# Three residual biases as accumulating DMA transfers in place of matmuls and of adds on GpSimd

## Chip, cores, metric

One core of one Trainium2 chip. The time is that of one execution of the program on the device in microseconds (us); the median of several runs is given. In texts and rows PE is TensorE, DVE is VectorE, ACT is ScalarE, POOL is GpSimd and SP is SyncE, which here only issues transfers.

## What is computed

Two layers on x, 8 batches of 512 rows of 512 columns, with a context of 77 rows. Each layer is a cross attention and a feed-forward block, each behind a layer norm without weights, each added to x:

```python
x = x + _L0_xattn_ref(_layernorm(x, axis=-1), ctx_1024, mask_BxS2_ik0, q_w, q_b, k_w, k_b, v_w, v_b)   # 16 heads of 32
x = x + _L0_ffn_ref(_layernorm(x, axis=-1), packed_weight, weight_scale, bias)     # ternary weights, x rounded to 8 bits; + bias
x = x + _L1_xattn_ref(_layernorm(x, axis=-1), ctx_1024, Wq, bq, Wk, bk, Wv, bv, Wo, bo)   # 16 heads of 64; "... bqhd,hde->bqe" + bo
x = x + _L1_ffn_ref(_layernorm(x, axis=-1), w_freq_real, w_freq_imag, bias)        # ifft(fft(x) @ w).real + bias
```

Three of the biases are vectors of 512 added to every row of the residual x: that of the first FFN (`bf0`), that of the second attention's output projection (`bo`), and that of the second FFN (`bf1`). They are what the change is about.

## The kernel before

x stays in SBUF as f32, one batch as 128 partitions x 4 tiles x 512 columns (`xs(b)`, in the tiles x1 and xr by batch). Products are taken as three matmuls of fp16 high and low parts (`products`, L322 to L327). The FFT block is one 512 x 512 matrix `m`, made in the prologue.

The work is a software pipeline over batches. `SLOTS` is a list of iterations of 18 slots, and every engine walks the same list in its own order of steps; tables by slot say what is done there: `FILLS` (which PSUM bank PE fills), `UNITS` (which eighth of an attention's softmax is worked on), `APPLY`, `LOWER` and `BIAS` (layer norm rows and biases), with `OWN_...` tables for the first and last iterations. Iteration i works on batch i in the first attention ("X") and the first FFN ("X f"), and on batch i-1 and i-2 in the second attention ("Y"), its output projection ("Z out") and the second FFN ("Z f").

A layer norm is named by (j, pair): stage j = 0 ahead of the first attention, 1 ahead of the first FFN, 2 ahead of the second attention, 3 ahead of the second FFN; pair 0 or 2 says which two of the four tiles. Its rows are made by ACT (`ln_apply`, L1169), by POOL as f32 (`rows`, L1001) and by DVE (`rows_low`, L1440), and SP turns them with a transposing DMA (`turn_rows`, L726). A unit of softmax goes through DVE (maxima), ACT (exp, L1144), DVE (sums), POOL (`normalise`, L986), ACT (high part, L1157), DVE or POOL (low part, L1520 or L991), and SP's transpose of the probabilities into `prT` (L710), which PE reads in the products with the values (L1728 for "Y").

How the three biases get into x before the change:

- `bf0`: POOL adds it to x in place, a pair of tiles at a time, at the slots of `BIAS` (10 for pair 0, 14 for pair 2), once the layer norm's rows have been read out of x (`add_bias`, L1004 to L1012; two `tensor_tensor` of 128 x 512). DVE's `add_to` for "X f" waits for it (`biased`).
- `bo` and `bf1`: each is split into three bf16 parts that lie in rows 0, 64 and 96 of a table (`added_row` on POOL, L940 to L952), and one more matmul per bank, with the stationary operand `pick` (whose three rows hold the inverse of the bank's scale), adds them in PSUM: L1754 at the end of `output` ("Z out"), L1776 at the end of `ffn1` ("Z f"). `add_to` (L1452 to L1457) then scales the bank and adds it to x.

Of the kernel before, what the change touches and what calls it, by code (L numbers as in the profile page):

```python
# [177 lines left out]
OWN_HEADWISE = {0: {("X", 0), ("X", 6), ("Y", 6), ("X", 2), ("Y", 1), ("X", 4), ("Y", 4), ("X", 7), ("Y", 3)},  # L178
# [3 lines left out]
OWN_LOW = {0: {("Y", 0), ("X", 6), ("X", 5), ("X", 1), ("Y", 1), ("X", 7)},  # L182
           1: {("Y", 0), ("Y", 2), ("X", 5), ("X", 1), ("Y", 1), ("X", 7)},
           6: {("Y", 0), ("X", 6), ("X", 5), ("X", 1), ("Y", 1), ("X", 7)}, 7: {("Y", 0), ("X", 1), ("Y", 1), ("X", 7), ("Y", 3)}}
# [134 lines left out]
BIASED = {e: n for n, e in enumerate(sum((listed(BIAS, g) for g in range(len(SLOTS))), []))}  # L319
# [10 lines left out]
def program(nc, x, ctxT, mask, wq0, bq0, wk0, bk0, wv0, bv0, packed, wscale, bf0,  # L330
# [7 lines left out]
    with keep:  # L338
# [12 lines left out]
        k["bo"] = sb(keep, "bo_b", [P, D], F32)  # L351
        k["bf0"] = sb(keep, "bf0_b", [P, D], F32)
# [17 lines left out]
F_E0, F_E1, F_PV0, F_OUT, F_WSC, F_M, F_BV0, F_BV1, F_N0, F_N1, F_IOUT, F_IM = range(12)  # L370
# [28 lines left out]
def layers(nc, k, x, scr_k0, scr_k1, scr_v0, scr_v1, scr_mask, out, inputs):  # L399

    here = ExitStack()
    with here:
# [3 lines left out]
        def sem(name):  # L406
# [20 lines left out]
        pick = sb("pick", [P, 2, P], BF16)  # L427
# [25 lines left out]
        ln_var, rstd_ready, ln_ready, ln_applied, ln_lowered, biased = (sem(n) for n in (  # L453
            "ln_var", "rstd_ready", "ln_ready", "ln_applied", "ln_lowered", "biased"))
# [8 lines left out]
        tern_rows, bias_rows, pool_step, bias_in = (sem(n) for n in ("tern_rows", "bias_rows", "pool_step", "bias_in"))  # L463
        added_in, row_made, output_scaled, spectrum_scaled = (sem(n) for n in ("added_in", "row_made", "output_scaled", "spectrum_scaled"))
        row_step = sem("row_step")
# [45 lines left out]
        unsplit = prT32[:, 0:2 * D].rearrange("p (n d) -> p n d", n=2)  # L511
        added = k["bo"][:, :].bitcast(BF16).rearrange("p (n d) -> p n d", n=2)
# [115 lines left out]
        PREP0 = 4  # L628
# [3 lines left out]
        def _(sp):  # L632
# [66 lines left out]
            def turn(stage, u, b):  # L699
# [4 lines left out]
                if reader in FILL:  # L704
                    sp.wait_ge(bank_full, FILL[reader] + 1)
                elif stage == "X" and b == 0 and u < 2:
                    sp.wait_ge(row_made, 2)
                elif stage == "X" and b == 0:
                    sp.wait_ge(lo_done, split_count("WF"))
# [49 lines left out]
            def load_added():  # L759
                for n, name in enumerate(("bo", "bf1")):  # L760
                    sp.dma_start(unsplit[:, n, :], a[name].partition_broadcast(P)).then_inc(added_in, 16)

            def load_value_bias():
# [3 lines left out]
                sp.dma_start(k["bf0"][:, :], a["bf0"].partition_broadcast(P)).then_inc(bias_in, 16)  # L767
# [56 lines left out]
            load_added()  # L824
# [91 lines left out]
        def _(pool):  # L916
# [23 lines left out]
            def added_row(n):  # L940
                v, o = unsplit[:, n, :], added[:, n, :]
                pool.wait_ge(added_in, 16 * 2)
                pool.tensor_scalar(o, v, 1.0, None, ALU.mult).then_inc(row_step, 1)
                pool.wait_ge(row_step, 4 * n + 1)
# [59 lines left out]
            def add_bias(j, pair, b):  # L1004
# [958 lines left out]
```

## Time and profile before

| | us |
|---|---|
| median of 3 runs | 1023.64 (1022.96 to 1023.77) |
| profiled execution, its own time | 1021.88 |
| its span on the engines | 1020.1 |
| PE busy | 881.5 |
| DVE busy | 820.4 |
| ACT busy | 657.0 |
| POOL busy | 490.9 |

The mean granted clock of PE is 0.964 of full speed. Busy times count executing instructions only; issues of transfers are not counted. The span runs from the first to the last instruction of the profiled execution, and the time of an execution contains a little more. Lines (L1754) are those of the kernel before. "A<-B" is the tensor written and the tensors read.

### The profile page before, as it was taken

The numbers are of one execution on the slowest core, as the hardware profiler recorded it, in microseconds if no ns is written. First come the engines' busy times: TensorE is split into PE (matmuls) and PEld (weight loads), VectorE is DVE, ScalarE is ACT, GpSimd is POOL, SyncE is SP. The second block draws the span as 40 slices with busy tenths as digits, with TensorE's granted clock in tenths as the row PEclk, the third lists the DMA queues.
The fourth block names the chain that finished last, engine by engine and source line by source line (L and its number), as shares of the span: only waits on it lengthen the run. The fifth ranks groups of instructions, "written<-read, shape, count | busy, mean of one in ns | idle before, by whom it ended". The sixth has DMA issues, their size and how long they took to land.

```text
span 1020.1 us, 18749 instructions
## 1 busy us (share of the span) xinstructions
PE 881.5 (86%) x6641; PEld 479.5 (47%) x6684; DVE 820.4 (80%) x1454; ACT 657.0 (64%) x1872; POOL 490.9 (48%) x527
## 2 busy tenths in 40 slices
PE   0788797977769989998999899989989997899598
PEld 0447574434335544554455445544554454444343
DVE  7998879798898789788978897899879878846623
ACT  2537854675777688768876877697578746615610
POOL 3726664542454465546545654665456534613311
PEclk9999999988789999999999999999999999899989
DMA  9772578594657557656784777387756654712705
GB/s 288 147 195 43 112 154 144 158 220 105 120 108 143 95 113 138 163 102 121 135 185 75 139 131 188 70 149 133 171 97 134 101 135 83 141 22 56 134 1 165
DMA packets 353788, 130.45 MB, mean 128 GB/s; under 512 B 334367, under 2 KB 343520, under 8 KB 350879
## 3 DMA queue, kind: packets, MB, share of 16 engines
q1 hardware_dynamic: 353695, 129.26, 61.2%
q8 instruction: 53, 0.87, 0.3%
q14 instruction: 40, 0.33, 0.1%
HBM read 33.57 MB, written 15.96 MB: 49 GB/s over the span
## 4 chain that ended last, share of the span: by engine, by line
PE 55%; DVE 22%; ACT 7%; DMA 6%; issue 5%; POOL 4%; SPq 2%; another core or an unknown queue 0%; ACTq 0%; DVEq 0%; POOLq 0%
PE wb L325 16%; PE wb L327 15%; PE wb L326 15%; DMA xT<-xh 3%; PE wb L1728 3%; DVE parts L1225 2%; ACT pr L1144 2%; DMA prT<-ph 2%; DVE ph L1520 2%; POOL pr L986 1%; DVE xh L1440 1%; DVE qc L1447 1%; ACT xh L1169 1%; DVE mx L1500 1%; DVE sm L1512 1%
## 5 line engine op out<-in xcount | busy, mean ns | idle before, releaser
L986 POOL TENSOR_TENSOR pr<-pr,sm 128x616 f32<-128x616 f32 x128 | 180.4, 1409 | 297.8 <-DVE sm L1515 297.8
L1144 ACT ACTIVATE pr<-scores,bound,factor 128x77 f32<-128x77 f32 x608 | 242.8, 418 | 7.0
L325 PE MATMUL wb<-xT,wq_hl 128*128 128x512 f16 (+1 forms) x400 | 154.4, 386 | 21.3 <-DMA xT<-xh 13.3
L326 PE MATMUL wb<-xT,wq_hl 128*128 128x512 f16 (+1 forms) x400 | 154.1, 385 | 0.0
L327 PE MATMUL wb<-xT,wq_hl 128*128 128x512 f16 (+1 forms) x400 | 153.8, 384 | 0.0
L1144 ACT ACTIVATION_READ_ACCUMULATOR pr<-scores,bound,factor 128x1 f32 x608 | 125.9, 207 | 0.0
L325 PE MATMUL wb<-wo_hl,qc 128*128 128x512 f16 x276 | 105.4, 382 | 9.5 <-DVE qc L1447 4.5
L1157 ACT ACTIVATE ph<-pr 128x618 f16<-128x618 f32 x128 | 93.7, 732 | 30.5 <-POOL pr L986 16.3
L327 PE MATMUL wb<-wo_hl,qc 128*128 128x512 f16 x276 | 105.3, 382 | 0.0
L326 PE MATMUL wb<-wo_hl,qc 128*128 128x512 f16 x276 | 105.1, 381 | 0.0
L1456 DVE SCALAR_TENSOR_TENSOR xr<-wb,factor,xr 128x512 f32<-128x512 f32 x72 | 52.6, 738 | 44.0 <-remote 23.7
L1520 DVE SCALAR_TENSOR_TENSOR ph<-pr,ph 128x618 f16<-128x618 f32 x81 | 74.5, 919 | 14.3 <-ACT ph L1157 14.1
L1728 PE MATMUL wb<-prT,v1b 103*64 103x512 f16 x576 | 70.6, 401 | 16.5 <-DMA prT<-ph 13.4
L1440 DVE TENSOR_TENSOR xh<-xn,xh 128x1024 f16<-128x1024 f32 x48 | 68.4, 1425 | 15.2 <-POOL xn L1001 6.9
L974 POOL TENSOR_SCALAR rstd<-moments 128x2 f32<-128x2 f32 (+1 forms) x49 | 20.0, 408 | 122.3 <-DVE moments L1411 121.9
L1169 ACT ACTIVATE xh<-xr,shift,rstd 128x512 f16<-128x512 f32 x72 | 55.9, 814 | 34.8 <-POOL shift L979 30.8
L1095 ACT ACTIVATE qc<-wb,bq_s 128x512 f16<-128x512 f32 x56 | 37.5, 693 | 54.0 <-PE wb L327 54.0
L325 PEld LDWEIGHTS wb<-xT,wq_hl 128*128 128x128 f16 x400 | 39.9, 100 | 68.5 <-issue 19.3
L325 PE MATMUL scores<-k1b,qc 128*128 128x154 f16 x224 | 49.8, 240 | 25.0 <-ACT pr L1144 11.3
L1403 DVE BATCH_NORM_STATS2 stats<-xr 128x6 f32<-128x512 f32 x96 | 64.6, 689 | 2.5
L991 POOL TENSOR_TENSOR ph<-pr,ph 128x618 f16<-128x618 f32 x47 | 64.7, 1377 | 3.2 <-ACT ph L1157 3.2
L327 PEld LDWEIGHTS wb<-xT,wq_hl 128*128 128x128 f16 x400 | 40.0, 100 | 48.4 <-issue 5.2
(237 smaller groups left out, 2282.6 us busy)
## 6 DMA issues: line engine op xcount, KB each, us to landing
xr<-in_x SPq DMA_DIRECT2D x6, 1024.0 KB, 5.9
out_x<-xr SPq DMA_DIRECT2D x5, 1024.0 KB, 4.5
xr<-in_wk SPq DMA_DIRECT2D x3, 1024.0 KB, 7.7
xr<-in_wq SPq DMA_DIRECT2D x3, 1024.0 KB, 8.3
xr<-in_wv SPq DMA_DIRECT2D x3, 1024.0 KB, 5.9
k1b<-scr_k SPq DMA_DIRECT2D x16, 154.0 KB, 3.2
scr_k<-k1b SPq DMA_DIRECT2D x7, 308.0 KB, 5.7
x<-in_x SPq DMA_DIRECT2D x2, 1024.0 KB, 6.8
```

The costliest lines, as they stand in the source:

```text
L325: pe.matmul(out, lhs(0), rhs(0), start=start, stop=False, **kw)
L326: pe.matmul(out, lhs(0), rhs(1), start=False, stop=False, **kw)
L327: return pe.matmul(out, lhs(1), rhs(0), start=False, stop=stop, **kw)
L986: pool.tensor_tensor(v, v, s, ALU.mult).then_inc(probs_ready, 1)
L991: pool.tensor_tensor(ph[:, U % 2, 1, :, :, 0:CH], pr[U % 3][:, :, 0:GKP].rearrange("p g (c n) -> p g c n", c=3), ph[:, U % 2, 0, :, :, 0:C ...
L1144: ins = act.activation(pr[U % 3][:, h // 4, cols], sc[:, U % 2, h // 4, cols], ACT.Exp, bias=bound[:, U % 2, h:h + 1], scale=k["factor"][: ...
L1157: act.activation(ph[:, U % 2, 0, :, :, 0:CH], pr[U % 3][:, :, 0:GKP].rearrange("p g (c n) -> p g c n", c=3), ACT.Copy, scale=1.0 if low_by ...
L1169: ins = act.activation(xh[:, n % 2, t - pair, 0, :], xs(b)[:, t, :], ACT.Identity, bias=shift[:, j, t:t + 1], scale=rstd[:, j, t:t + 1])
L1403: last = dve.bn_stats(stats[:, j, t, :], xs(b)[:, t, :])
L1440: dve.tensor_tensor(xh[:, n % 2, :, 1, :], xn[:, :, :], xh[:, n % 2, :, 0, :], ALU.subtract).then_inc(ln_lowered, 1)
L1520: dve.scalar_tensor_tensor(out=ph[:, U % 2, 1, :, :, 0:CH], in0=pr[U % 3][:, :, 0:GKP].rearrange("p g (c n) -> p g c n", c=3), scalar=PS, ...
L1728: return pe.matmul(bank[column:column + H1, :], v1b[0:CH, slot, h, g, :], prT[0:CH, :, g // 2, h1, g % 2, c, :], start=start, stop=stop, s ...
```

## The change

All three biases are now added to x by transfers that POOL issues: the bias row is read from HBM for every partition and both tiles of a pair, and added by the DMA engines to x in SBUF (`accum_op=ALU.add`), 512 KB each, 48 in all (3 biases, 8 batches, 2 pairs). For `bf0` the place is the old one, the slots of `BIAS`. For `bo` (j = 2) and `bf1` (j = 3) it is the end of POOL's work in the slot of `LOWER`. Each issue waits until the layer norm's rows have been read out of x. There is a semaphore for each of four transfers in turn and each bias, and DVE waits for it before the bank is added. The bias matmuls, the tables that they read, the loads for them, `added_row` and the deleted DVE operations on `pick` are gone. PE's lists of banks, the units and the slots are as before; the sets `OWN_HEADWISE` and `OWN_LOW` hold the same members in another order.

```diff
                 pool.wait_ge(ln_lowered if (j, pair) in ROWS_BY_DVE else ln_applied, APPLIED[j, pair, b] + 1)
                 if rows_by_pool(j, pair, b):
                     pool.wait_ge(rows_ready, POOL_ROWS[j, pair, b] + 1)
-                if b == 0:
-                    pool.wait_ge(bias_in, 16)
-                for t in (pair, pair + 1):
-                    ins = pool.tensor_tensor(xs(b)[:, t, :], xs(b)[:, t, :], k["bf0"][:, :], ALU.add)
-                ins.then_inc(biased, 1)
+                bias = inputs[{1: "bf0", 2: "bo", 3: "bf1"}[j]].rearrange("(u d) -> u d", u=1).partition_broadcast(P).broadcast_to([P, 2, D])
+                pool.dma_start(xs(b)[:, pair:pair + 2, :], bias, accum_op=ALU.add).then_inc(biased[j][BIASED[j, pair, b] % 4], 16)
...
                 for e in listed(BIAS, g):
                     add_bias(*e)
+                for e in later(LOWER, g):
+                    if e[0] > 1:
+                        add_bias(*e)
...
-            def added_row(n):
...
-BIASED = {e: n for n, e in enumerate(sum((listed(BIAS, g) for g in range(len(SLOTS))), []))}
+BIASED = {(j, pair, b): 2 * b + pair // 2 for j in (1, 2, 3) for b in range(B) for pair in (0, 2)}
...
+            def bias_added(j, pair, b):
+                n = BIASED[j, pair, b]
+                dve.wait_ge(biased[j][n % 4], 16 * (n // 4 + 1))
...
                 elif (stage, what) == ("Z", "out"):
+                    bias_added(2, n - n % 2, b)
                     add_to(use, f[:, F_OUT:F_OUT + 1])
                     residual_stats(3, use)
                 elif (stage, what) == ("X", "f"):
-                    dve.wait_ge(biased, BIASED[1, n - n % 2, b] + 1)
+                    bias_added(1, n - n % 2, b)
                     add_to(use, cscale[:, n:n + 1])
                     residual_stats(2, use)
                 else:
+                    bias_added(3, n - n % 2, b)
                     add_to(use, f[:, F_M:F_M + 1])
...
                 for j in range(ND1):
-                    products(pe, o, lambda h: qc[:, h, j, t * P:(t + 1) * P], lambda h: k["wo"][:, h, j, :], j == 0, False)
-                pe.matmul(o, pick[:, 0, :], added[:, 0, :], start=False, stop=True).then_inc(bank_full, 1)
+                    ins = products(pe, o, lambda h: qc[:, h, j, t * P:(t + 1) * P], lambda h: k["wo"][:, h, j, :], j == 0, j == ND1 - 1)
+                ins.then_inc(bank_full, 1)
...
                 for c in range(ND):
-                    products(pe, o, lambda h: xT4[:, t, h, c, :], lambda h: k["m"][:, h, c, :], c == 0, False)
-                pe.matmul(o, pick[:, 1, :], added[:, 1, :], start=False, stop=True).then_inc(bank_full, 1)
+                    ins = products(pe, o, lambda h: xT4[:, t, h, c, :], lambda h: k["m"][:, h, c, :], c == 0, c == ND - 1)
+                ins.then_inc(bank_full, 1)
```

Where the issues stand in POOL's order is not to be seen in the diff. At slots 9 and 10 of a steady iteration, POOL before; `x` and `xr` are the residuals of two batches, `bf_b` the loaded bias, `xn` the rows of (3, 0):

```order
L1001 TENSOR_SCALAR xn<-xr,rstd,shift 128x512 [waits ln_lowered,ln_ready]
L1001 TENSOR_SCALAR xn<-xr,rstd,shift 128x512
L1011 TENSOR_TENSOR x<-x,bf_b 128x512 [waits ln_applied]
L1011 TENSOR_TENSOR x<-x,bf_b 128x512
L986 TENSOR_TENSOR pr<-pr,sm 128x2x308 [waits sums_ready]
```

The same place now (line numbers are those of the changed kernel; `in_bf` is either FFN's bias in HBM):

```order
L973 TENSOR_SCALAR xn<-xr,rstd,shift 128x512 [waits ln_lowered,ln_ready]
L973 TENSOR_SCALAR xn<-xr,rstd,shift 128x512
L981 DMA xr<-in_bf 128x2x512 [waits rows_ready,ln_applied]
L981 DMA x<-in_bf 128x2x512 [waits ln_applied]
L958 TENSOR_TENSOR pr<-pr,sm 128x2x308 [waits sums_ready]
```

The pair of adds has become one issue, and ahead of it stands the issue for (3, 0), which waits for the rows just made. At slots 14 to 17, POOL before; `pr<-pr,sm` is a unit's normalisation, the rows are those of (3, 2) on xr and of (2, 0) on x (the next batch has the two tiles the other way round):

```order
L1011 TENSOR_TENSOR x<-x,bf_b 128x512 [waits ln_applied]
L1011 TENSOR_TENSOR x<-x,bf_b 128x512
L986 TENSOR_TENSOR pr<-pr,sm 128x2x308 [waits sums_ready]
L1001 TENSOR_SCALAR xn<-xr,rstd,shift 128x512 [waits ln_lowered,ln_ready]
L1001 TENSOR_SCALAR xn<-xr,rstd,shift 128x512
L986 TENSOR_TENSOR pr<-pr,sm 128x2x308 [waits sums_ready] x2
L1001 TENSOR_SCALAR xn<-x,rstd,shift 128x512 [waits ln_lowered,ln_ready]
L1001 TENSOR_SCALAR xn<-x,rstd,shift 128x512
L986 TENSOR_TENSOR pr<-pr,sm 128x2x308 [waits sums_ready]
```

And now:

```order
L981 DMA x<-in_bf 128x2x512 [waits ln_applied]
L958 TENSOR_TENSOR pr<-pr,sm 128x2x308 [waits sums_ready]
L973 TENSOR_SCALAR xn<-xr,rstd,shift 128x512 [waits ln_lowered,ln_ready]
L973 TENSOR_SCALAR xn<-xr,rstd,shift 128x512
L958 TENSOR_TENSOR pr<-pr,sm 128x2x308 [waits sums_ready]
L981 DMA xr<-in_bf 128x2x512 [waits rows_ready,ln_applied]
L958 TENSOR_TENSOR pr<-pr,sm 128x2x308 [waits sums_ready]
L973 TENSOR_SCALAR xn<-x,rstd,shift 128x512 [waits ln_lowered,ln_ready]
L973 TENSOR_SCALAR xn<-x,rstd,shift 128x512
L981 DMA x<-in_bo 128x2x512 [waits rows_ready,ln_applied]
L958 TENSOR_TENSOR pr<-pr,sm 128x2x308 [waits sums_ready]
```

The adds of (1, 2) have become an issue at the same place; an issue for (3, 2) stands between the two normalisations that followed each other, and one for (2, 0) (`in_bo`) behind its rows.

## Rows read from the trace of the kernel before

**Rows 1.** The page, part 1: busy us, share of the span, instructions.

```profile
PE 881.5 (86%) x6641; PEld 479.5 (47%) x6684; DVE 820.4 (80%) x1454; ACT 657.0 (64%) x1872; POOL 490.9 (48%) x527
```

**Rows 2.** The page, part 4: the chain that ended last, share by engine.

```profile
PE 55%; DVE 22%; ACT 7%; DMA 6%; issue 5%; POOL 4%; SPq 2%; another core or an unknown queue 0%; ACTq 0%; DVEq 0%; POOLq 0%
```

**Rows 3.** A window of the steady state; the first line names the columns.

```profile
core 0: us, PE busy (x) PEld busy (x) DVE busy (x) ACT busy (x) POOL busy (x), PEclk, DMA share, GB/s
365.00:464.00 99.00, 93.82 (x734) 49.28 (x736) 83.47 (x151) 76.15 (x234) 53.45 (x60) 0.98 0.68 133
```

**Rows 4.** Groups by line: busy us, mean ns of one, idle before.

```profile
L1011 POOL TENSOR_TENSOR xr<-xr,bf_b 128x512 f32<-128x512 f32 x24 | 33.7, 1426 | 0.0
L1011 POOL TENSOR_TENSOR x<-x,bf_b 128x512 f32<-128x512 f32 x8 | 10.4, 1322 | 0.0
L1776 PE MATMUL wb<-bo_b,pick 128*128 128x512 bf16 x22 | 8.3, 379 | 0.0
L1754 PE MATMUL wb<-bo_b,pick 128*128 128x512 bf16 x16 | 6.1, 379 | 0.0
```

**Rows 5.** Timeline of PE: start us, us, engine, line, operation.

```profile
395.57 0.38 PE L1776 MATMUL wb<-bo_b,pick 128*128 128x512 bf16 x1
395.79 0.38 PE L325 MATMUL wb<-m_hl,xT 128*128 128x512 f16 x1
```

**Rows 6.** All waits of PE from 411 to 461: us, times, longest.

```profile
PE wb L325 <- DVE qc L1447: 0.3, 1, 0.3
```

**Rows 7.** Timeline of PE; in brackets idle before and its releaser.

```profile
385.53 4.08 PE L1728 MATMUL wb<-prT,v1b 103*64 103x512 f16 x36 [0.63 <-DMA prT<-ph]
390.72 1.67 PE L1763 MATMUL wb<-tern,qiT 128*128 128x512 bf16 x7 [0.46 <-DVE qc L1447]
...
405.70 1.05 PE L1728 MATMUL wb<-prT,v1b 103*64 103x512 f16 x8
```

**Rows 8.** Timeline of the tail.

```profile
1009.90 0.38 PE L1776 MATMUL wb<-bo_b,pick 128*128 128x512 bf16 x1
...
1010.32 0.75 DVE L1456 SCALAR_TENSOR_TENSOR xr<-wb,factor,xr 128x512 f32<-128x512 f32 x1 [2.06 <-PE wb L1776]
```

**Rows 9.** Timeline of POOL; in brackets idle before and its releaser.

```profile
378.41 3.13 POOL L1011 TENSOR_TENSOR xr<-xr,bf_b 128x512 f32<-128x512 f32 x2
...
389.13 1.77 POOL L986 TENSOR_TENSOR pr<-pr,sm 128x616 f32<-128x616 f32 x1 [2.81 <-DVE sm L1515]
...
395.46 1.66 POOL L986 TENSOR_TENSOR pr<-pr,sm 128x616 f32<-128x616 f32 x1 [3.06 <-DVE sm L1515]
...
447.16 2.49 POOL L1011 TENSOR_TENSOR xr<-xr,bf_b 128x512 f32<-128x512 f32 x2
```

**Rows 10.** Timeline of SP's queue: an issue of a load.

```profile
428.99 0.35 SPq L737 DMA_DIRECT2D x<-in_x  x1
```

**Rows 11.** Timelines of POOL and DVE, first batch.

```profile
130.92 2.95 POOL L1011 TENSOR_TENSOR x<-x,bf_b 128x512 f32<-128x512 f32 x2
...
139.57 0.75 DVE L1456 SCALAR_TENSOR_TENSOR x<-wb,cscale,x 128x512 f32<-128x512 f32 x1 [0.17 <-PE wb L1763]
```

**Rows 12.** The page, part 6: DMA issues, KB each, us to landing.

```profile
xr<-in_x SPq DMA_DIRECT2D x6, 1024.0 KB, 5.9
```

**Rows 13.** DMA engines, 3 to 12 in 40 slices: GB/s.

```profile
GB/s 285 416 416 372 372 350 373 405 405 394 383 350 434 492 237 386 328 400 437 291 437 473 510 291 328 112 190 78 74 151 333 256 400 364 328 473 328 473 364 437
```

**Rows 14.** DMA engines, 378 to 387 in 40 slices: busy, GB/s; SP's issue.

```profile
DMA  0000000499999998899999700000896000000299
GB/s 0 0 0 0 0 0 0 90 231 208 214 205 217 216 173 163 171 217 218 266 206 119 5 0 3 8 9 10 191 290 137 0 0 0 0 0 0 51 223 215
...
380.45 1.45 SPq L710 DMA_TRANSPOSE prT<-ph  x1
```

**Rows 15.** Waits of PE in three iterations, 365 to 662: us, times, longest.

```profile
PE wb L1763 <- DVE qc L1447: 2.8, 3, 1.2
...
PE wb L1728 <- DMA prT<-ph: 1.2, 2, 0.6
```

More of the change, by code:

```diff
@@ L350, in program @@
         k["bq1"] = sb(keep, "bq1_s", [P, ND1], F32)
-        k["bo"] = sb(keep, "bo_b", [P, D], F32)
-        k["bf0"] = sb(keep, "bf0_b", [P, D], F32)
         k["bf1"] = sb(keep, "bf1_b", [P, D], F32)
@@ L369 @@
 M_SHIFT = 1.0 / 512.0
-F_E0, F_E1, F_PV0, F_OUT, F_WSC, F_M, F_BV0, F_BV1, F_N0, F_N1, F_IOUT, F_IM = range(12)
+F_E0, F_E1, F_PV0, F_OUT, F_WSC, F_M, F_BV0, F_BV1, F_N0, F_N1 = range(10)
 def split_count(name, parts=None):
@@ L452, in layers @@
         turned = [sem(f"turned{u}") for u in range(8)]
-        ln_var, rstd_ready, ln_ready, ln_applied, ln_lowered, biased = (sem(n) for n in (
-            "ln_var", "rstd_ready", "ln_ready", "ln_applied", "ln_lowered", "biased"))
+        ln_var, rstd_ready, ln_ready, ln_applied, ln_lowered = (sem(n) for n in (
+            "ln_var", "rstd_ready", "ln_ready", "ln_applied", "ln_lowered"))
+        biased = {j: [sem(f"biased{j}{i}") for i in range(4)] for j in (1, 2, 3)}
         rows_ready = sem("rows_ready")
@@ L462, in layers @@
         tern_in, kb_in, vb_in, small_in, dft_in = sem("tern_in"), sem("kb_in"), sem("vb_in"), sem("small_in"), sem("dft_in")
-        tern_rows, bias_rows, pool_step, bias_in = (sem(n) for n in ("tern_rows", "bias_rows", "pool_step", "bias_in"))
-        added_in, row_made, output_scaled, spectrum_scaled = (sem(n) for n in ("added_in", "row_made", "output_scaled", "spectrum_scaled"))
-        row_step = sem("row_step")
+        tern_rows, bias_rows, pool_step = (sem(n) for n in ("tern_rows", "bias_rows", "pool_step"))
         keys_cleared, values_cleared = sem("keys_cleared"), sem("values_cleared")
@@ L510, in layers @@
         vb0 = wq1_32[:, 7 * D:8 * D]
-        unsplit = prT32[:, 0:2 * D].rearrange("p (n d) -> p n d", n=2)
-        added = k["bo"][:, :].bitcast(BF16).rearrange("p (n d) -> p n d", n=2)
         mraw = qiT32[0:1, 0:ROWS].bitcast(I32).rearrange("o (b n) -> o b n", b=B)
@@ L626, in spread_of @@
             return sc[:, n % 2, 0, 384:384 + P]
-        PREP0 = 4
+        PREP0 = 3
         block = here.enter_context(nc.Block())
@@ L705, in turn @@
                     sp.wait_ge(bank_full, FILL[reader] + 1)
-                elif stage == "X" and b == 0 and u < 2:
-                    sp.wait_ge(row_made, 2)
-                elif stage == "X" and b == 0:
+                elif stage == "X" and b == 0 and u >= 2:
                     sp.wait_ge(lo_done, split_count("WF"))
@@ L938, in bias_row @@
                 pool.wait_ge(bias_rows, n + 1)
-            def added_row(n):
[L941 to L944, printed above, removed]
-                pool.tensor_tensor(v[64:128, :], v[64:128, :], o[64:128, :], ALU.subtract).then_inc(row_step, 1)
-                pool.wait_ge(row_step, 4 * n + 2)
-                pool.tensor_scalar(o[64:128, :], v[64:128, :], 1.0, None, ALU.mult).then_inc(row_step, 1)
-                pool.wait_ge(row_step, 4 * n + 3)
-                pool.tensor_tensor(v[96:128, :], v[96:128, :], o[96:128, :], ALU.subtract).then_inc(row_step, 1)
-                pool.wait_ge(row_step, 4 * n + 4)
-                pool.tensor_scalar(o[96:128, :], v[96:128, :], 1.0, None, ALU.mult).then_inc(row_made, 1)
-                pool.wait_ge(row_made, n + 1)
             def fold(use):
@@ L1047, in _ @@
                     bias_row("WV1", k["bf1"], brow[:, 2 * D:3 * D], F_BV1, 2, 64)
-                if (i, s) == WHEN["POOL added row 0"]:
-                    added_row(0)
-                if (i, s) == WHEN["POOL added row 1"]:
-                    added_row(1)
                 for e in groups_at(g):
@@ L1376, in first_maxima @@
                 dve.memset(ones[:, :], 1.0).then_inc(prep, 1)
-                dve.memset(pick[:, :, :], 0.0).then_inc(prep, 1)
                 dve.wait_ge(prep, PREP0)
-                for row in (0, 64, 96):
-                    ins = dve.memset(pick[row:row + 1, :, :], 1.0)
-                step(ins)
                 dve.wait_ge(eye_in, 16)
```

26 lines of the change are left out of this document (4 added, 22 removed), and 6 rows, old and new, of the table OWN_HEADWISE.

## Prediction

> **What bounds the kernel now.** I read the page first, then a window over a steady iteration, then the waits of TensorE (PE), then timelines of GpSimd (POOL) and of the DMA engines around the places where the change puts a transfer. The page says that PE is busy for 86% of the span and VectorE (DVE) for 80% [rows 1], and that the chain of work that ended last is PE for 55% and DVE for 22%, with POOL at 4% [rows 2]. The steady stretch is tighter than the average: in 99 us PE is busy 93.82, DVE 83.47, POOL 53.45, at a granted clock of 0.98 [rows 3]. The reader is to see that PE has only some 5 us of slack per iteration, so that work taken from PE is worth nearly its own length unless a wait takes its place, and that POOL has some 45 us of slack, so that work taken from POOL is worth little by itself.
>
> **What is removed from PE.** 64 bias matmuls, 32 in the second attention's output projection (L1754) and 32 in the spectral FFN (L1776). The records say 379 ns each [rows 4], but matmuls are pipelined: the bias matmul starts at 395.57 and the next one at 395.79 [rows 5], so it costs 0.216 us of PE's time (the step of its neighbours too). 64 x 0.216 = 13.8 us in all; an iteration of the loop holds eight, 1.73 us.
>
> How much of that reaches the end? The four of the output projection stand between 411 and 461, where PE waits 0.3 us in all [rows 6], so their 0.86 us per batch should show: 32 x 0.216 = 6.9 us. The four of the FFN stand between 395 and 405, just ahead of a block of attention products at 405.70 that reads transposed probabilities and found them there with nothing to spare [rows 7]. I count them as gained, another 6.9 us, but all of these except six in the tail are a share that a wait can take back. In the tail PE alone sets the end: DVE's add at 1010.32 waited 2.06 us for the bias matmul at 1009.90 [rows 8], so those 6 x 0.216 = 1.3 us are safe as long as the last transpose comes in time.
>
> **What is removed from POOL and DVE.** 32 adds, 24 of 1426 ns and 8 of 1322 ns [rows 4], 44 us in all, in pairs of 2.5 to 3.1 us [rows 9], and ten small instructions in the prologue. POOL stood idle for DVE's sums soon after each pair, so this costs and gains nothing. A pair can slow what DVE does beside it; if each of the 16 pairs gave DVE 0.25 us at a place that matters, that would be -4 us, which I keep as a bound only. DVE loses a few operations of a few hundred ns on the deleted table in the prologue: nothing.
>
> **What is added on POOL.** 48 issues of a 512 KB transfer, six per steady iteration. No row shows a transfer issued by POOL. The nearest rows bound an issue from below by 0.35 us, SP's issue of a load [rows 10], and from above by a pair of adds, 3.13 us [rows 9]. I take 0.8 us, nearer to the issue, which it is. The issue of (stage 1, pair 2) takes the place of the adds at 378.41, those of (3, 0) and (1, 0) the place of the adds at 447.16; (3, 2) and (2, 0) come after the products and rows that end at 386.3 and 392.4, where POOL then sat idle for 2.81 and 3.06 us [rows 9]. So up to 2.8 us per issue POOL's next normalisation waits for DVE just as before. If an issue were longer, the normalisations at 389.13 and 395.46 would be late, and these feed transposes.
>
> The waits ahead of the issues (on rows applied by ScalarE and rows scaled by POOL) are on work that ended before, so I cost them at nothing; behind them on POOL stands the next normalisation.
>
> **What is added for DVE.** It now waits for a landed transfer before it adds a bank. The tightest place is the first batch: POOL's adds began at 130.92, and DVE took the bank at 139.57 [rows 11], 8.6 us later. A load of 1024 KB took 5.9 us to land [rows 12]; behind a 0.8 us issue that makes 6.7, in time. Stages 2 and 3 have more. Cost nothing; if this cover went, each us of lateness would stand once for a pair of tiles.
>
> **What is added on the DMA engines.** This term decides. Each transfer reads the bias from HBM and x from SBUF, adds, and writes x. No row shows an accumulating one. From below: 512 KB at the rate of the first big loads, a mean of 348 GB/s over 9 us [rows 13], is 1.5 us of the sixteen engines. The transposes run at about 215 GB/s [rows 14]; 512 KB at that rate is 2.4 us. From above: twice the bytes at that rate, 4.9 us. I take 2.0, between a load and a transpose, since it is a load that does more. Six per iteration are 12 us on engines that are 68% busy [rows 3], which makes 80%: there is room, so the place matters, not the sum. The place is (1, 2), issued at 378.4. Its data phase falls at about 380 to 383, and there the engines are full from 379.6 to 383.0 with two transposes of probabilities. The second of them, issued at 380.45 [rows 14], is what PE's block at 385.53 waits 0.63 us for [rows 7]. There is no slack: over three iterations PE waits 1.2 us for such transposes [rows 15]. So the accumulating transfer pushes that block back by its own engine time, 2.0 us. After the block PE waits 0.46 us for DVE anyway, at 390.72 [rows 7], which takes up that much. Net 1.54 us for each of the seven batches in which that attention runs beside the next batch's FFN: 7 x 1.54 = 10.8 us. The other five of an iteration, at 386 to 396, 419 and 447, meet transposes whose readers come several us later: nothing.
>
> The Trainium skill's page DMA: Bandwidth & Descriptors (section Anatomy of one DMA — SWDGE (gpsimd) path) fits a plain transfer issued from GpSimd by 2.0 us plus its bytes at 436 GB/s. For 512 KB that is an estimate of 1.2 us of moving and 3.2 us to landing; by 1.2 us the collision would cost 7 x 0.74 = 5.2 us, and the time would be 5.6 us under mine. No run here shows such a transfer, and the loads of this trace move more slowly.
>
> **Sum.** -6.9 (output projection) - 6.9 (FFN) + 10.8 (collision) = -3.0 us. The profiled execution took 1021.88 us (span 1020.1, 1.8 us around it), so 1018.9; it lies 1.76 us under the median of 1023.64, so I forecast a median of **1020.6 us**. A measurement of this kernel tells about 0.2%, 2.05 us, from no change.
>
> **Rivals.**
>
> *Full gain.* The transfer falls into the idle slices after 383.0 [rows 14], or its engine time is small, and nothing collides: -13.8, 1009.8 us. For it: the engines have over 1 us of idle time right behind the transposes. Against: the issue stands ahead of the transpose that matters.
>
> *The saving goes into other waits.* PE arrives earlier at 405.70 and does not find the probabilities there, because DVE, at 83.47 of 99 us [rows 3], sets the pace of their softmax. The 26 x 0.216 = 5.6 us of the FFN's matmuls outside the tail are lost. With the collision as forecast that is -3.0 + 5.6 = +2.6; with 1.5 us of engine time in place of 2.0, -0.9. Between the two, about 1024.5. For it: PE waits 2.8 us for DVE in three iterations [rows 15] and the block at 405.70 had no spare time. Against: the chain is mostly PE.
>
> *The collision is worth more than the matmuls (slower).* One mechanism at the same place: an accumulating transfer whose engine time is over 0.46 + 13.8 / 7 = 2.43 us loses more at 385.53 than PE saves. At 3.3 us: 7 x 2.84 = 19.9, less 13.8: +6.1, 1029.7 us. At 4.9: 31.1 - 13.8 = +17.3, 1040.9. For it: a read, an add and a write should not be cheaper than a load. Against: it holds only if the transfer is on the engines before that transpose is through.
>
> *The issue stalls POOL (slower).* DVE and POOL slow each other: POOL's pair at 378.41 took 3.13 us, the same pair at 447.16 only 2.49 [rows 9]. If an issue took 3.8 us, one us more than the idle time behind it, at two places per iteration on the way to PE, it would cost 7 x 2 = 14 on top of the sum: +11, 1034.6. The Trainium skill's page SBUF — State Buffer (section A bandwidth-pool intuition that's wrong) has a mechanism of that kind: a transfer issued from GpSimd of about 620 ns took about 3100 ns beside a DVE copy, as its descriptors could not be written. No run here shows such a stall.
>
> **How the numbers follow.** Forecast 0.35; full gain 0.16; saving lost to waits 0.20; collision worth more 0.22; POOL stalled 0.07. Faster by over 0.2%: the full gain and most of the forecast, whose own range is 1017 to 1023: 0.48. Within 0.2%: most of the lost saving and the rest of the forecast: 0.23. Slower by over 0.2%: 0.29. The range reaches from the full gain to a little beyond the collision at 3.3 us, which leaves out about one in ten on each side: 1010 to 1032.
>
> **What would show it.** Right: PE's wait ahead of the attention block that was at 385.53 rises from 0.63 to about 2.5 us, ended by the transposes; the stretches 395 to 405 and 411 to 461 are 0.86 us shorter each; POOL's normalisations still wait for DVE. The collision is wrong if the transposes at that place land as soon after their issue as now; POOL's cover is wrong if its 2.81 us of idle time become none and ScalarE begins to wait for normalised rows; DVE's cover is wrong if its adds of banks wait for a transfer. A time above 1032 or under 1010 says that a step was left out.

## The result, and the profile after

The changed kernel takes 1121.25 us (median of 4 runs, 1112.25 to 1124.8) where the kernel before takes 1023.3: a ratio of 1.0952, interval 1.0906 to 1.0998. It is 98 us slower; 1020.6 was forecast, in a range up to 1032. Its profiled execution is its fastest, 1112.25 us with a span of 1110.0.

The page of the changed kernel: busy time by engine, the chain of work that ended last, the queue of transfers that POOL issues, and those transfers with their KB and us from issue to landing:

```profile
PE 888.2 (80%) x6603; PEld 488.7 (44%) x6620; DVE 815.7 (73%) x1445; ACT 660.2 (59%) x1872; POOL 484.1 (44%) x533
...
PE 30%; DMA 24%; DVE 21%; ACT 10%; SPq 5%; issue 5%; POOL 4%; ACTq 0%; DVEq 0%; POOLq 0%
...
q0 software_dynamic: 13056, 25.17, 15.6%
...
xr<-in_bf POOLq DMA_DIRECT2D x24, 512.0 KB, 6.9
xr<-in_bo POOLq DMA_DIRECT2D x12, 512.0 KB, 6.2
x<-in_bf POOLq DMA_DIRECT2D x8, 512.0 KB, 7.3
```

Beside [rows 1, 2]: no engine is busy for much longer, but the chain that was 55% PE is now 30% PE and 24% DMA. The new queue holds the sixteen engines for 15.6% of 1110.0 us; over 48 transfers that is 3.6 us each. A window of the same kernel in the steady state:

```profile
core 0: us, PE busy (x) PEld busy (x) DVE busy (x) ACT busy (x) POOL busy (x), PEclk, DMA share, GB/s
510.00:620.00 110.00, 92.27 (x717) 50.23 (x718) 82.33 (x148) 74.39 (x230) 50.87 (x59) 0.92 0.82 146
```

Almost the same work as in 99 us before [rows 3] takes 110 us, the DMA share has gone from 0.68 to 0.82, and the granted clock from 0.98 to 0.92, a mean between PE's two levels of 1.2 and 2.4 GHz; PE stands still for 17.7 us of this window, where it was 5.2. What it waits for, and what ACT waits for, over the whole run (us, times, longest), the changed kernel:

```profile
PE scores L325 <- ACT pr L1112: 66.0, 12, 12.9
PE wb L1689 <- DMA prT<-ph: 30.3, 11, 6.2
PE wb L325 <- DMA xT<-xh: 23.0, 4, 11.6
...
ACT ph L1125 <- DMA prT<-ph: 59.2, 30, 14.9
ACT xh L1137 <- DMA xT<-xh: 52.6, 5, 12.5
```

The same answers for the kernel before:

```profile
PE scores L325 <- ACT pr L1144: 14.0, 11, 3.7
PE wb L1728 <- DMA prT<-ph: 13.4, 7, 6.2
PE wb L325 <- DMA xT<-xh: 13.3, 6, 3.7
...
ACT ph L1157 <- DMA prT<-ph: 14.0, 9, 3.7
ACT xn L1172 <- DMA xT<-xh: 5.2, 5, 1.3
ACT xh L1169 <- DMA xT<-xh: 1.3, 2, 1.1
```

The largest growth on PE, 52 us, is not a wait for a transpose but for ACT's exponentials. ACT waited 6.5 us in all for transposes of rows before (ahead of `xh` and of `xn`) and waits 52.6 us now, 46 us longer. One place shows how the two hang together. The changed kernel at slots 9 and 10, in the timelines of POOL and ACT (idle before and its releaser in brackets):

```profile
470.30 2.52 POOL L981 DMA_DIRECT2D xr<-in_bf  x2 [2.71 <-ACT xh L1137]
...
485.93 0.81 ACT L1137 ACTIVATE xh<-x,shift,rstd 128x512 f16<-128x512 f32 x1 [10.38 <-DMA xT<-xh]
```

And two pieces of its chain (start, us, what):

```profile
471.29 14.54 DMA xT<-xh
...
489.14 0.94 ACT pr L1112 x5
```

POOL issues (3, 0) and (1, 0) back to back. One us later SP issues the transpose of the rows of (3, 0), which lands after 14.54 us. ACT has to write the rows of a later layer norm into the one of its two buffers `xh` that this transpose still reads, and stands for 10.38 us with everything queued behind it, the exponentials first. In the kernel before, the transpose issued at 451.47 landed after 4.2 us, at 455.7, and ACT wrote the buffer at 455.81 without a wait, 0.1 us later (its landing, then ACT):

```profile
DMA to landing us min/median/max: 4.2/4.2/4.2
...
455.06 0.67 ACT L1095 ACTIVATE qc<-wb,bq_s 128x512 f16<-128x512 f32 x1
455.81 0.81 ACT L1169 ACTIVATE xh<-x,shift,rstd 128x512 f16<-128x512 f32 x1
```

### The profile page after: what moved, and what is told of

Read it like the earlier page. It is cut to its first block, busy times and chain, and to the rows that moved or that the text cites. A ratio compares the mean times of both kernels' runs of the same rounds, so it can differ in the third digit from the quotient of the medians.

```text
span 1110.0 us, 18730 instructions
## 1 busy us (share of the span) xinstructions
PE 888.2 (80%) x6603; PEld 488.7 (44%) x6620; DVE 815.7 (73%) x1445; ACT 660.2 (59%) x1872; POOL 484.1 (44%) x533
## 3 DMA queue, kind: packets, MB, share of 16 engines
q1 hardware_dynamic: 353263, 128.47, 59.7%
q0 software_dynamic: 13056, 25.17, 15.6%
## 4 chain that ended last, share of the span: by engine, by line
PE 30%; DMA 24%; DVE 21%; ACT 10%; SPq 5%; issue 5%; POOL 4%; ACTq 0%; DVEq 0%; POOLq 0%
DMA xT<-xh 9%; DMA prT<-ph 9%; PE wb L325 8%; PE wb L327 7%; PE wb L326 7%; PE wb L1689 5%; ACT pr L1112 4%; SPq L718 2%; DVE parts L1193 2%; ACT xh L1137 2%; DVE ph L1482 2%; DVE mx L1462 2%; SPq L702 2%; DVE xh L1396 2%; DVE stats L1359 1%
## 5 line engine op out<-in xcount | busy, mean ns | idle before, releaser
L325 PE MATMUL wb<-xT,wq_hl 128*128 128x512 f16 (+1 forms) x400 | 151.8, 380 | 14.8 <-DMA xT<-xh 7.9
L326 PE MATMUL wb<-xT,wq_hl 128*128 128x512 f16 (+1 forms) x400 | 151.4, 379 | 0.0
L327 PE MATMUL wb<-xT,wq_hl 128*128 128x512 f16 (+1 forms) x400 | 151.4, 378 | 0.0
L1125 ACT ACTIVATE ph<-pr 128x618 f16<-128x618 f32 x128 | 93.4, 730 | 62.9 <-DMA prT<-ph 59.2
L1396 DVE TENSOR_TENSOR xh<-xn,xh 128x1024 f16<-128x1024 f32 x48 | 66.0, 1375 | 64.9 <-ACT xn L1140 52.5
L325 PE MATMUL scores<-k1b,qc 128*128 128x154 f16 x224 | 53.1, 253 | 73.1 <-ACT pr L1112 63.4
L1689 PE MATMUL wb<-prT,v1b 103*64 103x512 f16 x576 | 78.8, 435 | 38.2 <-DMA prT<-ph 30.3
L1689 PEld LDWEIGHTS wb<-prT,v1b 103*64 103x64 f16 x576 | 42.5, 124 | 70.9 <-issue 42.1
L946 POOL TENSOR_SCALAR rstd<-moments 128x2 f32<-128x2 f32 (+1 forms) x49 | 14.3, 292 | 129.2 <-DVE moments L1367 128.7
L325 PEld LDWEIGHTS wb<-xT,wq_hl 128*128 128x128 f16 x400 | 39.4, 99 | 60.0 <-issue 6.3
```

Of the source, the lines that this page charges most:

```text
L325: pe.matmul(out, lhs(0), rhs(0), start=start, stop=False, **kw)
L326: pe.matmul(out, lhs(0), rhs(1), start=False, stop=False, **kw)
L327: return pe.matmul(out, lhs(1), rhs(0), start=False, stop=stop, **kw)
L1125: act.activation(ph[:, U % 2, 0, :, :, 0:CH], pr[U % 3][:, :, 0:GKP].rearrange("p g (c n) -> p g c n", c=3), ACT.Copy, scale=1.0 if low_by ...
L1396: dve.tensor_tensor(xh[:, n % 2, :, 1, :], xn[:, :, :], xh[:, n % 2, :, 0, :], ALU.subtract).then_inc(ln_lowered, 1)
L1689: return pe.matmul(bank[column:column + H1, :], v1b[0:CH, slot, h, g, :], prT[0:CH, :, g // 2, h1, g % 2, c, :], start=start, stop=stop, s ...
```

## Experiments

The theory after this: a transfer holds the DMA engines while a transpose behind it waits, and the transpose is late for ACT, which wants its buffer, or for PE. Rivals: the traffic as such; the addition in the transfer; one hot row of HBM; a fixed cost of each transfer; POOL's queue.

**No bias at all.** The loops that call `add_bias` are gone, and DVE's waits.

```diff
-                for e in listed(BIAS, g):
-                    add_bias(*e)
-                for e in later(LOWER, g):
-                    if e[0] > 1:
-                        add_bias(*e)
```

> Leaves out: all three biases (no transfer, no matmul, no add). This is what the removal alone is worth. If the whole loss comes from the 48 transfers, this is under the kernel before by the removed matmuls, 1010 to 1019 us. If part of the loss comes from the reordered waits or from PE's missing work, it stays above 1030 us.

1013.86 us, ratio to the kernel before 0.9909 (0.9884 to 0.9935). So the removal is worth 8.2 us where 13.8 were counted, and the 48 transfers cost 107.4 us. Its four executions differ with the granted clock: 1009.44 us at 0.964, 1013.48 to 1015.29 us at 0.956 to 0.958.

**Places, alone and together.** Transfers are kept at some places only, for example:

```diff
                 for e in listed(BIAS, g):
-                    add_bias(*e)
+                    if (e[0], e[1]) == (1, 2):
+                        add_bias(*e)
```

bf0 alone, both places:

> Leaves out: the biases bo and bf1. Only the 16 accumulating transfers of bf0 remain, at slots 10 and 14. Theory (the loss is the pair of transfers issued back to back at slots 9 and 10, behind which the transpose of (3, 0) lands 10 us late): with one of the pair gone, the transpose is some 4 us later than before instead of 10, so 1015 to 1045 us. Rival (every transfer costs alike, 98 / 48 = 2 us each): 16 x 2 above the run without biases, about 1045 to 1050 us.

bo and bf1 without bf0:

> Leaves out: the bias bf0. The 32 accumulating transfers of bo and bf1 remain, four per steady iteration. With no transfers the time was 1013.9, with the 16 of bf0 alone 1031.5, with all 48 1121.3. If the places add up, this run is at 1121 - 18 = about 1103 us. If the pair at slots 9 and 10 is the loss because it stands back to back, breaking it up here gives 1040 to 1070 us.

The place that the prediction named:

> Leaves out: bo, bf1, and bf0 on tiles 0 and 1. Only the eight transfers of (1, 2) remain, the one place at which the prediction saw a collision, worth 7 x (3.7 - 0.46) = 23 us with the data phase of 3.7 us that was measured. If that holds: 1013.9 + 23 = 1037 us. If the run with all 16 transfers of bf0 (1031.5) bounds it, it is between 1016 and 1031 us; and if this place is harmless, 1013 to 1017 us.

bo alone:

> Leaves out: bf0 and bf1. The 16 transfers of bo remain, (2, 0) and (2, 2). bo and bf1 together cost 53.5 us over the run without biases. If each place costs in proportion to the data phase that lies ahead of a transpose, this is half of it, 1035 to 1045 us; if the prediction was right that these two places meet transposes whose readers come late, 1014 to 1020 us, and bf1's places are the loss.

bf1's two places, each alone:

> Leaves out: all but the transfers of (3, 0), bf1 on tiles 0 and 1. By subtraction of the runs with bo alone (1028.6) and with bo and bf1 (1067.4), bf1's two places cost 39 us together. Theory (the place of (3, 0), right ahead of its own transpose, which ScalarE waits for, is the worst even with one transfer): 1030 to 1045 us. Rival (alone it is as harmless as the others, 12 to 15 us for 8 to 16 transfers): under 1028 us.

> Leaves out: all but the transfers of (3, 2), bf1 on tiles 2 and 3. If (3, 0) holds most of bf1's 39 us, this run is at 1016 to 1025 us. If the transfer of (3, 2), which stands ahead of the transposes of slot 16, holds as much, 1030 to 1045 us. If neither alone reaches 1028, the places cost more together than alone.

| transfers kept | median us | ratio to before | over no bias |
|---|---|---|---|
| none | 1013.86 | 0.9909 (0.9884 to 0.9935) | |
| (1, 2) | 1025.88 | 1.0027 (1.0011 to 1.0043) | 12.0 |
| (1, 0) and (1, 2) | 1031.45 | 1.0086 (1.0069 to 1.0103) | 17.6 |
| (2, 0) and (2, 2) | 1028.57 | 1.0060 (1.0043 to 1.0077) | 14.7 |
| (3, 0) | 1021.22 | 0.9992 (0.9979 to 1.0004) | 7.4 |
| (3, 2) | 1022.89 | 1.0011 (0.9992 to 1.0030) | 9.0 |
| all of stages 2 and 3 | 1067.41 | 1.0458 (1.0396 to 1.0519) | 53.6 |
| all | 1121.25 | 1.0952 (1.0906 to 1.0998) | 107.4 |

Each median carries some us of scatter, and so do the differences in the last column (the interval of the first row alone is 5 us wide). No place is bad alone: about 6 to 12 us for eight transfers, (1, 0) by subtraction, some 1 us each. The parts, 17.6 + 14.7 + 7.4 + 9.0, make 48.7; the other 58.7 us exist only when they run together. bf0 with the rest costs 107.4 - 53.6 - 17.6 = 36.2 more than the two apart, and stages 2 and 3 together 53.6 - 31.1 = 22.5 more than their parts. My expectation that (3, 0) holds most of bf1's share fell, and so did its rival for (3, 2); (1, 2) alone was expected at 1037 us if its whole engine time came through, which it did not.

ACT's waits for transposes of rows tell which transfers meet. Without any bias they are 6.0 us in all. With (3, 0) alone, with stages 2 and 3, and with bf0 alone (the last two lines):

```profile
ACT xh L1138 <- DMA xT<-xh: 17.6, 5, 4.5
...
ACT xh L1135 <- DMA xT<-xh: 18.8, 5, 4.4
...
ACT xh L1134 <- DMA xT<-xh: 5.2, 5, 2.2
ACT xn L1137 <- DMA xT<-xh: 2.0, 4, 0.9
```

The places of stages 2 and 3 add 13 us to these waits and bf0's 1 us, but all together add 46.6 (52.6 in all).

**The pair held.** In the steady iterations the issues of (3, 0) and (1, 0) wait until the transpose of (3, 0) has landed; number and size of the transfers stay.

```diff
-                for e in listed(BIAS, g):
+                held = [e for e in later(LOWER, g - 1) if e[:2] == (3, 0)] if g else []
+                for e in held:
+                    pool.wait_ge(*rows_of(*e))
+                for e in listed(BIAS, g):
                     add_bias(*e)
-                for e in later(LOWER, g):
-                    if e[0] > 1:
+                for e in held + later(LOWER, g):
+                    if e[0] == 2 or e[:2] == (3, 2) or e in held:
                         add_bias(*e)
```

> All three biases by accumulating transfers; but in the steady iterations the pair (3, 0) and (1, 0) waits until the transpose of (3, 0) has landed. Theory (that collision is the loss): most of the 98 us come back in the iterations in which the pair is held, 1035 to 1065 us. Rival (all six places cost alike, or the traffic as such): 1100 us or more, since number and size of the transfers are the same.

1084.44 us (1077.93 to 1095.25), ratio 1.0586 (1.0550 to 1.0622): 37 us come back, much as the 36.2 us by which bf0 and the rest cost more together. That is less than expected: what holding the pair undoes is a third of the loss, not most of it. The hold has a price of its own, as POOL now stands 47.8 us for these transposes, and it was not separated.

**Three buffers for the rows**, so that ACT needs a late transpose one layer norm later; the counts of `rows_turned` go by 3 with it.

```diff
-        xh = sb("xh", [P, 2, 2, 2, D], F16)
+        xh = sb("xh", [P, 3, 2, 2, D], F16)
...
-                if n >= 2:
-                    act.wait_ge(rows_turned[n % 2], 16 * (n // 2))
+                if n >= 3:
+                    act.wait_ge(rows_turned[n % 3], 16 * (n // 3))
```

> The changed kernel with three buffers instead of two for the layer norm's rows (xh), so that ScalarE may write the next rows while the transposes of two older ones are still to land. Theory (a late transpose stops ScalarE, which waited 52.6 us for it, and ScalarE's late exponentials stop PE, 66 us): these two waits shrink to under 20 us and the time falls by 25 to 60 us, to 1060 to 1095. Rival (the transposes' readers on PE wait for them anyway): less than 15 us of gain, the wait of PE for xT grows instead.

1079.62 us, ratio 1.0552 (1.0513 to 1.0591), 42 us back without a transfer moved. PE's waits now:

```profile
PE wb L325 <- DMA xT<-xh: 41.9, 9, 11.8
...
PE scores L325 <- ACT pr L1112: 12.9, 10, 4.1
```

The wait for ACT has gone from 66.0 to 12.9 us, below that of the kernel before; part of it came back as PE's own wait for the same transposes, 23.0 to 41.9.

**Both edits**, the held pair and the third row buffer, in one kernel.

> The pair held until the transpose of (3, 0) has landed, and three buffers for the layer norm's rows, together; each alone gave 1084.4 and 1079.6 us, 37 and 42 us under the changed kernel. If both undo the same thing (that late transpose, which stops ScalarE), together they give about as much as one, 1070 to 1085 us. If they undo two different things, the gains add to 79: about 1042 us.

1085.52 us, ratio 1.0609 (1.0584 to 1.0633). No more than one alone, as expected if both undo the same thing. The traces say what that is. The kernel of the next experiment in which the pair is held too, with two buffers for the rows, has these waits:

```profile
ACT xn L1143 <- DMA xT<-xh: 14.2, 6, 3.5
ACT xh L1140 <- DMA xT<-xh: 1.5, 2, 1.1
...
PE scores L325 <- ACT pr L1115: 14.7, 11, 4.1
```

ACT's wait for the rows' transposes falls from 52.6 to 15.7 us, and PE's wait for ACT from 66.0 to 14.7, nearly as with the third buffer. So the cost of the pair runs in the main through ACT's buffer.

**Three buffers for the probabilities**, with two for the rows; then the same with the pair held.

```diff
-        ph = sb("ph", [P, 2, 2, 2, 3, P], F16)
+        ph = sb("ph", [P, 3, 2, 2, 3, P], F16)
...
-                if U >= 2:
-                    before = [v for v in UNIT if UNIT[v] == U - 2][0]
+                if U >= 3:
+                    before = [v for v in UNIT if UNIT[v] == U - 3][0]
```

> The changed kernel with three buffers instead of two for the probabilities' high and low parts (ph), and two for the rows: ScalarE's waits for prT's transposes (59.2 us in the changed kernel) shrink to under 25. If these waits are on the path, 1085 to 1110 us. If the wait for the rows' transposes (52.6 us) sets the pace, within 10 us of 1121.

> The pair held, as in the run that took 1084.4 us, and three buffers for the probabilities. If ScalarE's stop at a buffer whose transpose is late is what is left of the loss (9 us per iteration over the run without biases), 1030 to 1060 us. If PE waits for the late transposes themselves, 1075 to 1090 us.

1122.12 us (ratio 1.0956, 1.0922 to 1.0990) and 1091.79 us (1.0665, 1.0628 to 1.0703). ACT's wait for `prT` did go, and the time did not. In the first of the two kernels:

```profile
PE wb L1689 <- DMA prT<-ph: 37.4, 10, 7.4
...
ACT ph L1125 <- DMA prT<-ph: 14.8, 4, 5.6
```

59.2 us of waiting on ACT became 14.8, and nothing came of it. PE's wait for the probabilities rose by 7.1 us and ACT's for the rows' buffer stayed at 47.3; where the rest went was not traced. That idea fell.

**The same transfers without the addition.**

```diff
-                pool.dma_start(xs(b)[:, pair:pair + 2, :], bias, accum_op=ALU.add).then_inc(biased[j][BIASED[j, pair, b] % 4], 16)
+                pool.dma_start(xs(b)[:, pair:pair + 2, :], bias).then_inc(biased[j][BIASED[j, pair, b] % 4], 16)
```

> Changes the computation: the same 48 transfers from the same queue, but each writes the bias over x instead of adding it. Theory (the accumulating transfer is slow on the engines, 3.4 to 4 us and up to 9.8 us of data phase): a plain one needs under 2.5 us, and the time falls to 1015 to 1050 us. Rival (it is the traffic or the queue of GpSimd, whatever is done with the data): it stays at 1100 to 1125 us.

1075.58 us, ratio 1.0528 (1.0485 to 1.0570). The queue's row on the page:

```profile
q0 software_dynamic: 6912, 25.17, 11.0%
```

11.0% of 1074.2 us over 48 is 2.5 us each instead of 3.6, in half as many packets. So 46 of the 107 us go with the addition, and 62 stay for a plain write at the same places: the time lies between what the theory and its rival expected. The packets changed along with the addition, so the 46 us are not the price of the addition alone.

**Half the bytes.**

```diff
-                pool.dma_start(xs(b)[:, pair:pair + 2, :], bias, accum_op=ALU.add).then_inc(biased[j][BIASED[j, pair, b] % 4], 16)
+                pool.dma_start(xs(b)[:, pair:pair + 1, :], bias, accum_op=ALU.add).then_inc(biased[j][BIASED[j, pair, b] % 4], 16)
```

> Leaves out: the biases on the second tile of every pair. 48 accumulating transfers of 256 KB at the same places. Theory (what costs is the time that a transfer holds the engines ahead of a transpose, in proportion to its bytes): the 107 us between the run without biases (1013.9) and the changed kernel (1121.3) fall to half or less, 1040 to 1070 us. Rival (a fixed cost of each transfer: issue, start and completion): 1090 to 1121 us.

1074.99 us, ratio 1.0521 (1.0502 to 1.0539):

```profile
q0 software_dynamic: 6912, 12.59, 7.8%
```

1.7 us of engine time each (7.8% of 1073.1 over 48), and 61 of 107 us of loss. The loss follows the engine time in large part, a little outside what I expected, so some of it belongs to each transfer whatever its size.

**A row of its own for every partition** in HBM (`scr_bias`, filled in the prologue), once so that a partition's two tiles lie together, and once tile by tile:

```diff
-                bias = inputs[{1: "bf0", 2: "bo", 3: "bf1"}[j]].rearrange("(u d) -> u d", u=1).partition_broadcast(P).broadcast_to([P, 2, D])
+                bias = inputs["scr_bias"][j - 1]
```

> The same 48 accumulating transfers, but each reads its bias from a copy in HBM with rows of their own for every partition and tile, made once in the prologue. Theory A (all partitions reading one and the same 2 KB row is what makes a transfer slow: 3.7 us of data phase alone, where 512 KB at the rate of the loads of x would be 1.5): the data phase falls under 2.5 us and the time to 1030 to 1080 us. Theory B (packets of 2 KB through GpSimd's queue with an addition are slow wherever the bias lies): data phase 3.4 to 4.4 us as before, 1100 to 1125 us.

> Bias rows of their own in HBM for every partition and tile, as in the run that took 1158 us, but laid out so that the packets are of 2 KB as in the changed kernel, not of 4 KB. If the larger packets made that run slower (a transpose's small packets queue behind each), this one is back at 1110 to 1130 us. If reading 512 KB of distinct addresses did it, it stays at 1150 us or more.

1157.97 us (ratio 1.1330, 1.1294 to 1.1366) and 1127.03 us (1.1025, 1.1001 to 1.1049). The first, then the second, on the page:

```profile
q0 software_dynamic: 6912, 25.17, 15.0%
```

```profile
q0 software_dynamic: 13056, 25.17, 14.9%
```

Distinct rows are no faster, so a hot row is not the cause. With the same bytes, as many distinct addresses and nearly the same share of engine time, packets half as many and twice as large cost 31 us more. The Trainium skill's page DMA: Bandwidth & Descriptors (section SWDGE vs HWDGE vs iDMA) says that an engine takes turns between its internal queues, and that GpSimd's transfers and SP's use different ones; larger packets in one queue then mean longer turns for the small packets of a transpose. These two runs agree with that, without showing the turns.

**No transfer, no matmul: all three biases added by POOL** at the same places.

```diff
-                pool.dma_start(xs(b)[:, pair:pair + 2, :], bias, accum_op=ALU.add).then_inc(biased[j][BIASED[j, pair, b] % 4], 16)
+                for t in (pair, pair + 1):
+                    ins = pool.tensor_tensor(xs(b)[:, t, :], xs(b)[:, t, :], k[{1: "bf0", 2: "bo", 3: "bf1"}[j]][:, :], ALU.add)
+                ins.then_inc(biased[j][BIASED[j, pair, b] % 4], 1)
```

> All three biases added by GpSimd at the places where the changed kernel issues its transfers: 48 pairs of adds, no bias matmul, no transfer. POOL gets 4 more pairs per iteration, 4 x 2.5 = 10 us on 53 of 99 us. If POOL's idle time behind each place (2.7 to 3.1 us) covers a pair, the removed matmuls show as without any bias: 1010 to 1020 us. If not, the next normalisations are late: 1020 to 1040 us.

1025.45 us, ratio 1.0034 (1.0022 to 1.0046): slightly slower than before. Its adds:

```profile
L990 POOL TENSOR_TENSOR xr<-xr,bf_b 128x512 f32<-128x512 f32 x48 | 76.7, 1620 | 7.9 <-ACT xh L1147 7.5
```

An add takes 1620 ns instead of 1426 [rows 4], and there are 96 of them instead of 32. DVE, with the same 1445 instructions, is busy 830.2 us where it is 812.9 without any bias; its subtraction for the low parts of the rows takes 1530 ns instead of 1389. PE's saving did arrive on PE, whose busy time is 867.2 us against 881.5 [rows 1]. That POOL's and DVE's longer work took it back is likely, but was not taken apart further.

**The kernel before with bf1 of the first pair added by POOL**, where POOL had most idle time; 16 matmuls go.

```diff
                 for e in listed(BIAS, g):
                     add_bias(*e)
+                for e in later(LOWER, g):
+                    if e[:2] == (3, 0):
+                        add_last(*e)
...
-                pe.matmul(o, pick[:, 1, :], added[:, 1, :], start=False, stop=True).then_inc(bank_full, 1)
+                if t >= 2:
+                    ins = pe.matmul(o, pick[:, 1, :], added[:, 1, :], start=False, stop=True)
+                ins.then_inc(bank_full, 1)
```

> The kernel before, with one change: the bias bf1 of tiles 0 and 1 of each batch is added by GpSimd right behind the rows of (3, 0), where POOL sat idle for some 8 us behind the adds of bf0; 16 of the 64 bias matmuls go. If that place is free, PE's 16 x 0.216 = 3.5 us show in part: 1018.5 to 1021.5 us, a kernel faster than both. If the wait for DVE or for the transposes takes them back, 1021.5 to 1024 us; slower only if the adds there slow DVE.

1023.17 us, ratio 1.0014 (1.0001 to 1.0026). No kernel here is clearly faster than the one before, except the one without any bias.

## Why the prediction was wrong, step by step

**What bounds the kernel, and what removal is worth.** PE bound the steady state, and taking 64 matmuls away helped: 8.2 us, not 13.8. The rival on lost savings had 5.6 us of the 13.8 going into waits. The size is near, but the mechanism is not shown: without any bias PE's waits are as long as before (13.7 against 13.4 us for the probabilities in L1728's products, 14.6 against 14.0 for ACT's exponentials), and the execution with the granted clock of the kernel before, 0.964, took 1009.44 us, which is most of the gain. What is missing goes with a lower clock in the other three; why it was lower stays open.

**POOL's issue.** 0.8 us was taken; it took 1.20 to 1.69 us, under the 2.8 us of cover. This is the changed kernel's answer for that line (min, median, max in ns; then what POOL waited for ahead of it, and the landing of all 48):

```profile
L981 POOL DMA_DIRECT2D xr<-in_bf x24: 1200/1280/1688, 236.5 to 1090.6; - x24
...
  ACT xh L1137: 47.1, 11
...
DMA to landing us min/median/max: 6.0/6.8/18.8
```

POOL's cover held: its next normalisation still waits for DVE, 4.66 us behind the pair at 470.30. The stalled issue of the fourth rival, for which the Trainium skill's page SBUF — State Buffer (section A bandwidth-pool intuition that's wrong) was named, is not in this trace.

**The waits ahead of the issues.** They were put at nothing, as being on work that had ended. They were not: POOL stood 47.1 us in 11 of them for ACT's rows, and 13.7 us in five even with (3, 0) alone. So the issue of (3, 0) comes when ACT has just written the rows, and its transfer starts right ahead of their transpose.

**DVE's wait for the landing.** Right for the changed kernel: all its waits for these transfers are one of 0.7 us in the first batch. With bf0 alone it is one of 6.1 us, behind a landing that took longer.

**The engine time of a transfer.** 2.0 us was taken, between 1.5 and 4.9; it is 3.6. By the estimate after the Trainium skill's page DMA: Bandwidth & Descriptors (section Anatomy of one DMA — SWDGE (gpsimd) path), which is for a plain transfer, it would have landed 3.2 us after its issue; the shortest of the 48, which add, took 6.0.

**The collision at (1, 2).** Right in mechanism, and near in price by luck. PE's block there waits 3.02 us for its probabilities, against 0.63 [rows 7], where some 2.5 were forecast. The changed kernel, the block and the wait behind it:

```profile
514.24 5.76 PE L1689 MATMUL wb<-prT,v1b 103*64 103x512 f16 x36 [3.02 <-DMA prT<-ph]
520.81 1.67 PE L1722 MATMUL wb<-tern,qiT 128*128 128x512 bf16 x7 [0.16 <-DVE qc L1403]
```

Alone this place costs 12.0 us; the term said 10.8. PE's wait for the probabilities in these products, with (1, 2) alone and without any bias:

```profile
PE wb L1691 <- DMA prT<-ph: 28.0, 10, 6.5
...
PE wb L1683 <- DMA prT<-ph: 13.7, 9, 5.4
```

It is longer by 14.3 us, 2.0 for each of seven batches. But the term let the whole engine time come through, and with the 3.6 us that it was, it would have said 7 x (3.6 - 0.46) = 22.0 us. A size that was too small and a share that was too large cancelled.

**The step that failed** is the sentence that the other five transfers of an iteration "meet transposes whose readers come several us later: nothing". It looked at the readers of what a transpose writes and forgot the engine that waits to overwrite what it reads. ACT's later rows need the buffer, and before, the transpose issued at 451.47 was through only 0.1 us ahead of ACT. It also set each transfer beside the transposes alone, though the order showed two issued back to back at slots 9 and 10. The landing took 4.2 us before, takes 6.9 with (3, 0) alone, and 14.54 with all transfers, the pair ahead of it. In the run with (3, 0) alone, the piece of the chain is

```profile
451.50 6.92 DMA xT<-xh
```

and ACT's wait in that iteration

```profile
ACT xh L1138 <- DMA xT<-xh: 2.8, 1, 2.8
```

So the five places that were put at nothing cost 5.6 (by subtraction) + 14.7 + 7.4 + 9.0 = 36.7 us one by one, and another 58.7 us come when all six run together. With that, "there is room, so the place matters, not the sum" failed too.

**The rival on the other side** had the right sign, but not the loss: it priced one collision, at (1, 2), with 1029.7 to 1040.9 us. With the measured 3.6 us its rule gives 22.0 - 13.8 = 8.2 us more than before, and with that place alone the kernel was some 3 us slower than before (ratio 1.0027).

What stays open: the pair explains 36 to 42 us, shown from both sides, by moving the transfers and by giving ACT another buffer. The 22.5 us that the places of stages 2 and 3 cost more together than alone were not traced to a place; a third buffer for the probabilities did not find them. That the DMA engines, 68% busy before and 82% now, leave late transposes no room to catch up would fit, but is only argued.

## What to carry to other kernels

When a transfer is put into a tuned pipeline, ask of each transfer near it not only who reads its result but who waits to reuse its source; that engine may be far from the DMA queues, and everything behind it in its order is late as well. Look also at what an issue waits for: a transfer that is released by the same rows as a transpose starts beside it. Price transfers that are issued back to back together, and expect places that are harmless alone to add up to more than their sum where, as here, the engines are already two thirds busy. Here a matmul of 0.2 us, which keeps a bias off every shared queue, was the cheapest place for it that was found.

## What the hardware showed that was not expected

A transfer from GpSimd with 512 KB held the sixteen engines for 2.5 us as a plain write and for 3.6 us with the addition, while 1024 KB at the mean rate of the first big loads, 348 GB/s [rows 13], are 3.0 us. Whether its packets were of about 2 KB (13056 of them) or twice that (6912) changed the kernel by 31 us at nearly the same share of engine time. SP's own packets became slower beside them: they held the engines for 61.2% of 1020.1 us before, 624 us, and for 59.7% of 1110.0 us, 663 us, in the changed kernel, with slightly fewer bytes. And the clock went with the waits: 0.92 granted in the steady state where 0.98 was before, without any more work on PE.
